# A gated cross-attention and expert layer on one core: loads and turns of the lead-in moved, low parts moved to GpSimd, filler matmuls in two waits

## The diff under test

The x and K loads of batch 1 are issued right behind those of batch 0, those of batch 2 in step 0 behind the maxima rows, and the V load of batch 0 waits until the K rows of two groups are placed. In steps -2 and -1 the turns of the next group stand ahead of the maxima products, and VectorE's low parts are moved with them. All eight low parts of the second weights are made by GpSimd; the high parts 2 and 3 stand one place later in ScalarE's order, and all of 4 to 7 ahead of the last gate exponential. TensorE gets 20 matmuls of 512 columns into a free bank ahead of the late tiles, and 20 more ahead of the first expert block; their results aren't used.

```diff
--- before.py
+++ after.py
@@ -214,7 +214,7 @@
         s_w2 = [sem(f"w2_loaded{i}") for i in range(3)]
         s_2hi = sem("w2_hi_parts")
         s_2lo = sem("w2_lo_parts")
-        POOL_LO = 4
+        POOL_LO = E
 
         def w2_lo(eng, e):
 
@@ -466,7 +466,7 @@
 
                 def step(st):
                     if st.g() == 0:
-                        if st.on(8) and st.l >= 0:
+                        if st.on(8) and st.l >= 4:
 
                             sp.wait_ge(s_xg, st.batch(1, 0, 1))
                             sp.wait_ge(s_kg, st.batch(1, 0, 1))
@@ -476,6 +476,7 @@
                             sp.dma_start(len_c[:, 0:1], lens).then_inc(s_load, 16)
                             sp.dma_start(b_row, b_in.rearrange("(a s) -> a s", a=1).to_broadcast([B, S])).then_inc(s_load, 16)
                             load_batch(0)
+                            load_batch(1)
                             sp.dma_start(gates_in[:, 0:1], g_xattn.rearrange("(a s) -> a s", a=1).to_broadcast([P, 1])).then_inc(s_set, 16)
                             sp.dma_start(gates_in[:, 1:2], g_ffn.rearrange("(a s) -> a s", a=1).to_broadcast([P, 1])).then_inc(s_set, 16)
                             sp.dma_start(cen, cent).then_inc(s_set, 16)
@@ -514,9 +515,9 @@
                             i, before = turn_of(st, "TK")
                             sp.wait_ge(s_took[i], before + 1)
                             place_rows(stA, 1, g, 1, turnedL)
-                    if st.l == -3:
-                        sp.dma_start(xin[:, 1, :, :], x_d[1:2].rearrange("a p i d -> p (a i) d")).then_inc(s_x[1], 16)
                     if st.l == -2:
+
+                        sp.wait_ge(s_stk[1], 48 * 2)
                         load_v(0)
                     if st.on(1) and st.l >= 0:
 
@@ -524,8 +525,11 @@
                         sp.wait_ge(s_took[i], before + 1)
                         for t in range(2):
                             sp.dma_start(stB[98 + t:99 + t, st.g(1), :, :].bitcast(F32), mT[HG * t:HG * t + HG, :].bitcast(F32)).then_inc(s_md[(st.l + 1) % 2], 16)
-                    if st.l == -1:
-                        sp.dma_start(kin[:, 1, :, :], c_d[1:2, :, :, 0:D].rearrange("a p i d -> p (a i) d")).then_inc(s_k[1], 16)
+                    if st.l == 0:
+
+                        sp.wait_ge(s_xg, 1)
+                        sp.wait_ge(s_kg, 1)
+                        load_batch(2)
                     if st.g() == 1 and st.on(-5):
 
                         par = (st.l // 4 + 1) % 2
@@ -755,8 +759,8 @@
                                 place_k(st)
                         if s == 6 and st.on(1) and st.l >= 0:
                             take_maxima(st)
-                        if s in (0, 3) and st.l == G:
-                            for e in ((0, 1), (2, 3))[s // 3]:
+                        if s in (0, 4) and st.l == G:
+                            for e in ((0, 1), (2, 3))[s // 4]:
                                 w2_hi(e)
                         if s == 2 and st.on(-1):
 
@@ -801,11 +805,9 @@
                                    scale=rsb[:, t:t + 1]).then_inc(s_xn2, 1)
                     if t == 0:
                         gate_exp(late)
-                for e in range(4, 6):
+                for e in range(4, E):
                     w2_hi(e)
                 gate_exp(final)
-                for e in range(6, E):
-                    w2_hi(e)
                 for half, bank in ((0, psM[1]), (1, psS[0])):
                     act.wait_ge(t_dve, 1 + half)
                     act.activation(ranks[0:TILES, 4 * half:4 * half + 4, 0:P - 1],
@@ -880,6 +882,9 @@
                         turn_routes()
                     if st.l == -1:
                         turn_maxima(st)
+                    if st.l in (-2, -1):
+                        turn_rows(st, 0)
+                        turn_rows(st, 1)
                     for s in range(16):
                         u, j = s // 4, s % 4
                         if st.on(0):
@@ -911,7 +916,7 @@
                             values(st, -1, NT - 1)
                         if s == 2 and st.on(-1):
                             sums(st, -1)
-                        if s in (0, 3) and st.on(3):
+                        if s in (0, 3) and st.on(3) and st.l not in (-2, -1):
                             turn_rows(st, s // 3)
                         if s == 5 and st.on(1) and st.l >= 0:
                             turn_maxima(st)
@@ -961,6 +966,9 @@
 
                 pe.wait_ge(s_mx, 16 * G)
                 pe.wait_ge(s_exp, 16 * G)
+                pe.wait_ge(s_out, G)
+                for k in range(20):
+                    pe.matmul(psO[:, :], stB[0:98, 0, 0, 0:P], stB[0:98, 0, 1, :], start=True, stop=True)
                 turn_late(0)
                 turn_late(1)
                 score_late(0)
@@ -1148,6 +1156,8 @@
                     if st.l == -2:
                         set_routes()
                         take_routes()
+                        lo_part(st, 0)
+                        lo_part(st, 1)
                     for s in range(16):
                         if st.on(2):
 
@@ -1157,8 +1167,8 @@
                             dve.tensor_reduce(mx[:, s // 4, s % 4:s % 4 + 1], psM[s % 2][:, :], AX.X, ALU.max).then_inc(s_mx, 1)
                         if s == 0 and st.on(-6) and st.l <= G:
                             route_logit(st, s)
-                        if s in (1, 5) and st.on(3):
-                            lo_part(st, s // 5)
+                        if s in ((1, 2) if st.l == -1 else (1, 5)) and st.on(3) and st.l != -2:
+                            lo_part(st, int(s > 1))
                         if s in (5, 6, 12, 13, 14, 15) and st.g() == 1 and st.on(-6) and st.l <= G:
                             route(st, s)
                         late = 10 if st.l in (-2, -1) else 0
@@ -1501,6 +1511,8 @@
 
                     for i in range(2):
                         rank(i, psT[i], expert_of(pe, Block(None, 0), i), i + 1)
+                    for k in range(20):
+                        pe.matmul(psY[3][:, :], w2h[:, 0, 0, 0:P], w2h[:, 0, 0, :], start=True, stop=True)
                     rounds(pe, step)
 
                 @block.scalar
```

## The computation

```python
def attention(memory, query, b, seq_len):            # per batch: K, V are halves of memory
    Q = split_heads(query, 16) * 32 ** (-0.5)
    logits = einsum('bhqd,bhkd->bhqk', Q, K) + b     # plus -1e12 where a key is past seq_len
    return softmax(logits) @ V

def ffn(x, w1, b1, w2, b2, centroids, w_route):
    logits = cosine(x, centroids) + x @ w_route.T    # (rows, 8)
    gates = softmax of the two largest logits, 0 elsewhere
    h = gelu(einsum('bsd,edh->bseh', x, w1) + b1)    # 8 experts, 512 -> 256
    return einsum('bse,bsed->bsd', gates, einsum('bseh,ehd->bsed', h, w2) + b2)

x = x + tanh(g_xattn) * attention(ctx, layernorm(x), b, lens)
x = x + tanh(g_ffn) * ffn(layernorm(x), ...)
```

## The kernel as it stood

| what | value |
|---|---|
| median of 3 runs | 1841.51 us (1840.8 to 1842.31) |
| profiled execution | 1838.65 us, its span 1836.9 us |
| TensorE busy | 1718.4 us, 94% |
| VectorE, ScalarE, GpSimd busy | 74%, 65%, 67% |
| TensorE busy by slices of 45.9 us | 1 tenth in slice 1, 6 in slice 2, 4 in slice 29, 7 in slice 40, 9 or more in the others |
| granted TensorE clock by slices | 5 tenths in slice 29, 9 or more in the others |

### One profiled run, no edit

How to read it: one execution, slowest core, us unless ns; L and a number is a source line. 1 busy time by engine, 2 the same in 40 slices (tenths; PEclk the granted TensorE clock), 3 DMA queues, 4 the chain that set the end, 5 groups by cost and what they waited for, 6 DMA issues and landing times. The chain is left out here.

```text
span 1836.9 us, 33094 instructions
## 1 busy us (share of the span) xinstructions
PE 1718.4 (94%) x9714; PEld 1038.6 (57%) x9715; DVE 1364.6 (74%) x3007; ACT 1190.2 (65%) x2049; POOL 1224.8 (67%) x1395
## 2 busy tenths in 40 slices
PE   1699999999999999999999999999499999999997
PEld 1344545555555555555555555553378887878876
DVE  4677878878778788887887887773666776767765
ACT  4267677676776767767677676767256666666664
POOL 1257667585675857758577576654368888888886
PEclk9999999999999999999999999999599999999999
DMA  5979899898998989889889897974468888887784
GB/s 118 173 129 188 155 181 170 144 197 162 172 178 136 209 151 172 186 128 210 151 170 187 128 207 106 186 128 145 128 134 170 154 160 160 177 155 150 153 164 75
DMA packets 173099, 291.45 MB, mean 159 GB/s; under 512 B 38014, under 2 KB 42110, under 8 KB 172976
## 3 DMA queue, kind: packets, MB, share of 16 engines
q1 hardware_dynamic: 138704, 219.88, 62.1%
q0 software_dynamic: 32960, 67.68, 18.5%
q10 hardware_dynamic: 1312, 2.38, 0.8%
HBM read 127.09 MB, written 71.63 MB: 108 GB/s over the span
## 5 line engine op out<-in xcount | busy, mean ns | idle before, releaser
L1157 DVE TENSOR_REDUCE bank<-bank 128x1 f32<-128x512 f32 x1024 | 696.0, 690 | 255.0 <-PE bank L906 246.9
L751 ACT ACTIVATE prob<-bank 128x512 f32<-128x512 f32 x1024 | 593.1, 597 | 355.2 <-PE bank L894 354.1
L655 POOL TENSOR_TENSOR prob<-prob 128x512 f32<-128x512 f32 x252 | 315.8, 1294 | 319.0 <-PE bank L828 319.0
L894 PE MATMUL bank<-stB,stack_a_then_w_hi 100*128 100x512 f32 x1024 | 476.0, 466 | 16.0 <-ACT prob L751 13.7
L906 PE MATMUL bank<-stack_a_then_w_hi,stB 98*128 98x512 f32 x1024 | 423.1, 415 | 35.0 <-DMA stack_a_then_w_hi<-regrouped_then_w 19.7
L894 PEld LDWEIGHTS bank<-stB,stack_a_then_w_hi 100*128 100x128 f32 x1024 | 193.2, 189 | 248.4 <-ACT prob L751 176.3
L659 POOL TENSOR_TENSOR prob<-prob 128x512 f32<-128x512 f32 x252 | 315.5, 1295 | 0.0
L828 PE MATMUL bank<-prob,vin 128*32 128x512 f32 x2048 | 272.7, 605 | 0.7 <-ACT prob L751 0.7
L1429 POOL DMA_INDIRECT out_dram<-yout,scatter_ids x144 | 227.8, 1582 | 50.2 <-issue 38.1
L906 PEld LDWEIGHTS bank<-stack_a_then_w_hi,stB 98*128 98x128 f32 x1024 | 197.8, 193 | 84.7 <-DVE bank L1157 40.0
L1402 POOL DMA_INDIRECT rows_in<-xn_rows,gather_ids x152 | 181.6, 1195 | 71.5 <-issue 43.7
(11 more groups left out here) (202 smaller groups left out, 2160.7 us busy)
## 6 DMA issues: line engine op xcount, KB each, us to landing
stB<-regrouped_then_w SPq DMA_DIRECT2D x192, 256.0 KB, 5.7
stack_a_then_w_hi<-regrouped_then_w SPq DMA_DIRECT2D x183, 256.0 KB, 6.5
x_k_then_w<-in_x_dram SPq DMA_DIRECT2D x16, 1024.0 KB, 7.9
x_k_then_w<-in_ctx_dram SPq DMA_DIRECT2D x16, 1024.0 KB, 11.0
vin<-in_ctx_dram SPq DMA_DIRECT2D x16, 1024.0 KB, 8.7
xres<-in_x_dram SPq DMA_DIRECT2D x16, 1024.0 KB, 6.4
out_dram<-xres SPq DMA_DIRECT2D x16, 1024.0 KB, 7.2
xn_rows<-xn SPq DMA_DIRECT2D x60, 256.0 KB, 5.4
```

Source lines behind the costliest of these rows:

```text
L655: pool.tensor_tensor(first[:, j, :], first[:, j, :], more[:, j, :], ALU.add).then_inc(s_acc, 1)
L751: act.activation(prob_of(st, 0, u)[:, j, :], psS[j % 2][:, :], ACT.Exp).then_inc(s_exp, 1)
L894: pe.matmul(psS[j % 2][:, :], stA[0:100, g, j, kt * P:(kt + 1) * P], stB[0:100, g, j, :], start=True, stop=True).then_inc(s_qk, 1)
L1157: dve.tensor_reduce(mx[:, s // 4, s % 4:s % 4 + 1], psM[s % 2][:, :], AX.X, ALU.max).then_inc(s_mx, 1)
```

## Timing with the edit

Change in run time: -0.26%.

The changed kernel takes 1835.64 us (median of 9 runs, 1834.55 to 1838.85) against 1841.14 us (9 runs, 1838.9 to 1842.68): ratio 0.9974, 95% interval 0.9964 to 0.9984. It is 5.5 us faster; 14.5 us were forecast, and the time lies above the forecast's range of 1820 to 1834 us.

The account below looks back on a forecast made before the run. TensorE was taken as busy nearly throughout between the two ends, so savings there show in full: 1841.5 - 10 (lead-in) - 4.5 (seam, net) = 1827 us, range 1820 to 1834 us.

Parts of the forecast that it names:

- The lead-in: Before step 0: with turns ahead and loads away, the third group's products start at 70.5 us, about 10 us saved.
- That the gain would show in full: Between the two ends TensorE is busy nearly throughout, so a microsecond taken from lead-in or seam should show in full.
- nothing in the steady steps changes: Steps between lead-in and seam: they stay as before, with no gain or loss of their own.
- the strongest way to a slower kernel: Batch 2's 2 MB delay later rows, returning 10 us; low clock, overrunning fillers, high parts cost 2 us: about 1847 us; slower 0.03.
- The seam: Passage from last step to expert part: one loss and three gains, net 4.5 us saved.
- The high parts moved behind the sums copy: Seam, ScalarE: high parts now behind the sums copy push the last normalisation by about 2 us, a loss.
- The filler ahead of the late tiles: Seam, TensorE: if the filler holds the clock, late tiles and table save about 4 us.
- VectorE's low parts gone: Seam, gather at 1324.98 us: without VectorE's 4.62 us of low parts, which stretch the gather, 1.5 us is saved.
- The warm clock in the expert turns: Start of the expert part: TensorE's turns at a warm clock give about 1 us.

## Afterwards

### Why the prediction was wrong

**The lead-in: right.** It was forecast that the early turns and loads would let step 0's products start at 70.5 us, about 10 us sooner. They start at 70.70 instead of 80.88 us. The second group's products start without a wait, as forecast; the third's still wait 1.79 us for their rows. Which of the edits to the lead-in gave how much was not taken apart, but for batch 2's load, which takes 2.1 us of it when it stands in its old place.

**That the gain would show in full: the step that failed.** The forecast held that "nothing in the steady steps changes", and left the opposite, that batch 2's load gives the gain back, as the strongest way to a slower kernel. That way is what happened, for 6.4 of the 10.2 us. This is the main cause of the small result: batch 2's two loads of 1 MB, moved into step 0, stand in the queue in front of the rows that step 2 needs, together with 2 MB of residual and V loads; the rows land near 110 us, TensorE waits 4.32 us for them, and the step takes 24.87 us instead of 18.44. With batch 2's load cut to a few elements, which leaves work out, the wait was gone, the step took 18.43 us and the kernel 1828.29 us, 7.35 us less, of which 5.6 us stand when the seam, the passage from the last step to the expert part, begins. With that load alone put back to its old place step 2 did not wait, and the kernel took 1830.33 us, 5.3 us less and inside the forecast's range; 3.5 us of that stand when the seam begins, and the other 2.0 us came at the seam with the same code and are not explained by the load. The forecast named the danger and gave it little weight (0.03 for slower), without adding up the queue of the next step: rows for step 2 go out at 90.65 to 98 us behind 4 MB that the trace shows moving until near 98 us, and then need some 11 us.

On the order in the queue the Trainium skill (DMA: Bandwidth & Descriptors, section Queues, rings and completion order) states that on each DMA engine descriptors are consumed in ring order; the trace agrees, since the rows issued at 90.65 us move, at 131 to 145 GB/s, only after the loads at 382 to 387 GB/s have passed, near 98 us.

**What the wait cost beyond itself.** 6.4 us are the 4.32 us of waiting and 2.1 us of half clock: after the wait the granted clock is 0.50, the scores products take 0.80 instead of 0.50 us, and between 115 and 120 us it is at 0.93 again. From step 2's first scores product to its copy of the maxima rows it is 11.92 us (110.39 to 122.31), against 9.85 us in the run in which nothing waited and the clock stayed at 1.00 (106.60 to 116.45). The page TensorE: Matmul & The Clock Gate of the Trainium skill (section HAM oscillation — how this bites in real kernels) tells of a TensorE that waits for a DMA between two bursts and starts the second one at half rate; the trace agrees with 0.50 between 110 and 115 us.

**The seam: 4.5 us forecast, 1.0 us measured.** With the lead-in's part of the change alone the kernel took 1836.6 us, so the rest is worth 1.0 us, within the intervals nothing. By the profiles the seam, from ScalarE's first high part of the second weights in the last step to the first GELU of the expert part, took 1.0 us more than in the kernel before (58.5 against 57.5) in the changed kernel, and 1.0 us less (56.6 and 56.5) in the two runs that altered only batch 2's load. Term by term, in the changed kernel's profile:
- The high parts moved behind the sums copy were to cost 2 us; the last normalisation starts 7.17 us after the first high part instead of 5.27, 1.9 us later. This is read from the order in the traces; it was not undone alone.
- The filler ahead of the late tiles was to hold the clock and so save 4 us there and in the table. It didn't hold it: the granted clock was already at 0.50 when the filler began (1287.50 us) and stayed there until 1293 us; the filler only brought it back (0.92 between 1293 and 1295 us). So the turns are fast (0.63 us for four instead of 1.09), but the 20 matmuls took 7.53 us, the first turn came 2.7 us after the first late tile was ready, and by the table the clock is low again (0.50 between 1303 and 1305 us; the mask products take 0.32 us at the same pitch as before). From ScalarE's first high part to the first mask product it is 26.12 us, against 27.85 us in the run without fillers and 26.01 us in the kernel before. That the high parts' 1.9 us stand beside a gain of the fillers there fits these numbers, but the two were not taken apart.
- VectorE's low parts gone were to give 1.5 us; from VectorE's last copy of the table to the first expert turn it is 0.6 us (14.54 against 15.14). VectorE's low part of the first weights (1.21 us) now falls beside the same gather, which takes 2.12 us instead of 1.96.
- The warm clock in the expert turns was to give 1 us. The first eight turns did take 1.09 us instead of 1.97, but the next eight took 1.91 instead of 1.84, and the first 24 products behind them 7.67 us instead of 5.86: the granted clock fell to 0.50 near 1328 us, between the turns and ahead of these products, and stayed there until 1334 us. In the run without fillers it was 1.00 from 1332 us on, and the products took 5.86 us. By this profile the fillers cost more here than they gave.

### What to carry to other kernels

A load that is moved is still in the queue: add up, step by step, the bytes that stand in front of each transfer that an engine will wait for, also one and two steps later, because a stage that now starts 10 us sooner also needs its rows 10 us sooner. A quiet place for a large load is one where the transfers beside it have time to spare; here the same 2 MB cost 2.7 us in one place and 6.4 us in another. Filler matmuls have to be looked at together with what follows them: here they started after the clock had fallen, overran their wait by 2.7 us, and shifted the time at which the clock fell next, so that the products behind lost 1.8 us.

### What the runs showed of the hardware that was not expected

A wait of 4.32 us in the middle of dense work cost 2.1 us more in half clock, while the maxima products of the lead-in take 0.77 to 0.80 us before and after its waits, against 0.40 to 0.50 later, though the granted clock is shown as 1.00 there (38 to 52 us). In the run with batch 2's load put back the clock was still 0.98 in the first half microsecond of the filler (1283.5 to 1284 us) and fell to 0.50 (1284 to 1286 us) while its matmuls ran back to back; before them TensorE had paused three times, for 0.78, 1.50 and 0.69 us. Loads from HBM moved at 382 to 387 GB/s and placed rows at 131 to 145 GB/s, so that 1.5 MB of rows take about as long, some 11 us, as 4 MB of loads.
